# A third PSUM bank for the scores of the row maxima, and another bank for the turned maxima, in a fused attention kernel on one core

### What is the reference?

```python
def emha(x, wr, br, wqkv, we, be):                 # one layer; x: columns after layer norm
    xr = jnp.einsum('bdn,ed->ben', x, wr) + br[None, :, None]
    t = xr.transpose(0, 2, 1)
    q, k, v = jnp.split(t @ wqkv.T, 3, axis=-1)    # E = 144, 8 heads of 18
    n = n_tok // SF                                # 4096 // 4 = 1024
    q, k, v = (rs(q), rs(k), rs(v))                # (b, 8, 4, n, 18)
    attn = jax.nn.softmax(jnp.einsum('bhsnd,bhsmd->bhsnm', q, k) * SCALE, axis=-1)
    o = jnp.einsum('bhsnm,bhsmd->bhsnd', attn, v)
    ...
    return jnp.einsum('ben,fe->bfn', o, we) + be[None, :, None]
...
for wr, br, wqkv, we, be in (layer 1, layer 2, layer 3):
    cols = unfold(t)
    t = fold(emha(layernorm_cols(cols, ln_g, ln_b), wr, br, wqkv, we, be) + cols)
```

### What was edited?

`two` gets a third bank and `misc` is now that bank; the main loop's `p1` takes the three banks in turn (`p1_bank`), and waits for the maximum of the tile three before it instead of two before it. The scores of the first head, computed ahead of the loop (`alone`), keep two banks. The maxima's parts are turned in the last 64 words of `aux[1]`, or of `wsum` ahead of the loop; `turn_c` of the first kind is issued one q later, and has waits for the other users of `aux[1]`. Lines that are empty are left out of the diff.

```diff
--- before.py
+++ after.py
@@ -206,10 +206,13 @@
         def bank(name):
             return ctx.enter_context(nc.psum_tensor(name, [P, BANK], F32))
         score = [bank("score0"), bank("score1")]
-        two = ctx.enter_context(nc.psum_tensor("two", [P, 2, BANK], F32))
+        two = ctx.enter_context(nc.psum_tensor("two", [P, 3, BANK], F32))
         wsum = bank("wsum")
-        misc = bank("misc")
+        misc = two[:, 2, :]
         aux = [bank("aux0"), bank("aux1")]
+        turned, turned_alone = (t[:, BANK - P // 2:BANK].bitcast(BF16) for t in (aux[1], wsum))
         consts_in = sem("consts_in")
         setup_dve = sem("setup_dve")
@@ -326,6 +329,11 @@
         pro_stat, pro_rstd = misc, wsum[:, :]
         gbank = [score[0][:, :], score[1][:, :]]
+        def p1_bank(k, par, alone):
+            return two[:, k % 2 if alone else (k + par) % 3, :]
         block = ctx.enter_context(nc.Block())
@@ -718,11 +726,17 @@
                 if part == 3:
                     last.then_inc(fold_ready, 1)
-            def p1(n, par, s, q, i):
+            def p1(n, par, s, q, i, alone=False, second=False):
                 tile = slice(s * SPAN + q * P, s * SPAN + (q + 1) * P)
-                pe.wait_ge(max_done, FAR + 64 * n + 2 * (8 * s + q) + i - 1)
-                mm(two[:, i, :], Q6[0:PROD, par, tile],
+                k = 2 * (8 * s + q) + i
+                if alone or (par == 0 and k < 2):
+                    pe.wait_ge(max_done, FAR + 64 * n + k - 1)
+                elif second and k < 3:
+                    pe.wait_ge(max_done, FAR + 64 * n)
+                else:
+                    pe.wait_ge(max_done, FAR + 64 * n + k - 2)
+                mm(p1_bank(k, par, alone), Q6[0:PROD, par, tile],
                    K6[0:PROD, par, s * SPAN + i * BANK:s * SPAN + (i + 1) * BANK],
                    start=True, stop=True).then_inc(p1_ready, 1)
@@ -745,11 +759,11 @@
                               Pt[:, kt % 4, j * QB:(j + 1) * QB], start=(kt == 0), stop=(kt == KT - 1))
                 last.then_inc(pv_done, 1)
-            def turn_c(n, half):
+            def turn_c(n, half, alone=False):
                 pe.wait_ge(c_step, START + 5 * (2 * n + half + 1))
                 pe.wait_ge(ct_ready, START + 2 * n + half)
-                pe.transpose(misc[:, BANK - P // 2:BANK].bitcast(BF16),
+                pe.transpose(turned_alone if alone else turned,
                              cparts[:, half, :, :].rearrange("p a k -> p (a k)"), identb[:, :]).then_inc(tr_ready, 1)
             def project_alone(g, par, first=None):
@@ -763,7 +777,8 @@
                     if t == 1:
                         spread_rstd(g, pro_rstd)
                         if first == 1:
-                            turn_c(0, 0)
+                            pe.wait_ge(rstd_done, START + g + 1)
+                            turn_c(0, 0, alone=True)
                 if first != 1:
                     for j in range(4):
                         stats(g + 1, pro_stat, j)
@@ -778,7 +793,7 @@
                 if k % KT == 0:
                     pe.wait_ge(qk_in[0][k // KT], START + 96)
                 for half in range(2):
-                    p1(0, 0, k // KT, k % KT, half)
+                    p1(0, 0, k // KT, k % KT, half, alone=True)
             for j in range(4):
                 stats(0, pro_stat, j)
@@ -802,7 +817,7 @@
                         q = KT * s + i
                         for half in range(2):
                             if nxt:
-                                p1(n + 1, 1 - par, s, i, half)
+                                p1(n + 1, 1 - par, s, i, half, second=first)
                             p2(n, par, s, i, half)
                             if half == 0 and i % 2 and i >= 3:
                                 pv(n, s, i - 3)
@@ -812,17 +827,24 @@
                                 pv(n - (0 if s else 1), (s - 1) % SPLIT, KT - 1)
                             if half == 0 and post and par == 0 and q in fold_slots:
                                 fold(p, fold_slots.index(q), 2 * g - 1 if pre else 2 * UN, p + 1)
-                        if i == 3 and s == 0:
+                        if pre and 1 <= q < 5:
+                            stats(g, aux[1], q - 1)
+                        if i == 4 and s == 0:
+                            if not pre:
+                                pe.wait_ge(vt_used, START + 2 * UN)
                             turn_c(n, 1)
                         if i == 3 and s == 2 and nxt:
+                            if pre:
+                                pe.wait_ge(qn_ready, START + 4 * g + 2)
                             turn_c(n + 1, 0)
                         if pre:
-                            if 1 <= q < 5:
-                                stats(g, aux[1], q - 1)
                             if q == 12:
+                                pe.wait_ge(ct_ready, START + 2 * n + 2)
                                 spread_rstd(g, aux[1][:, :])
                             if q in qkv_slots:
                                 k = qkv_slots.index(q)
+                                if k == 9:
+                                    pe.wait_ge(ct_ready, START + 2 * n + 3)
                                 qkv(g, par, k // 3, k % 3, folded, g - LEAD + 2)
                             if q in (27, 28):
                                 turn_v(g, q - 27)
@@ -1128,9 +1150,10 @@
                                          in1=parts[:, t, 0, :], op0=ALU.add,
                                          op1=ALU.subtract).then_inc(r_ready, 1)
-            def row_max(n, s, q, i):
+            def row_max(n, par, s, q, i, alone=False):
                 dve.wait_ge(p1_ready, FAR + 64 * n + 2 * (8 * s + q) + i + 1)
-                dve.tensor_reduce(mxs[:, s // 2, i, (s % 2) * 8 + q:(s % 2) * 8 + q + 1], two[:, i, :],
+                dve.tensor_reduce(mxs[:, s // 2, i, (s % 2) * 8 + q:(s % 2) * 8 + q + 1],
+                                  p1_bank(2 * (8 * s + q) + i, par, alone),
                                   AX_X, ALU.max).then_inc(max_done, 1)
             def split_c(n, half, step):
@@ -1151,10 +1174,10 @@
                     op = dve.tensor_tensor(cparts[:, half, 2, :], cres[:, :], cparts[:, half, 1, :], ALU.subtract)
                 op.then_inc(c_step, 1)
-            def take_c(n, half):
+            def take_c(n, half, alone=False):
                 dve.wait_ge(tr_ready, START + 2 * n + half + 1)
                 dve.wait_ge(c_stored[half], START + 48 * n)
-                dve.tensor_copy(cT[:, half, :], misc[0:48, BANK - P // 2:BANK].bitcast(BF16)).then_inc(ct_ready, 1)
+                dve.tensor_copy(cT[:, half, :], (turned_alone if alone else turned)[0:48, :]).then_inc(ct_ready, 1)
             def invert_den(m):
@@ -1179,7 +1202,7 @@
                     if t == 1:
                         scale(g, 0)
                         if first == 1:
-                            take_c(0, 0)
+                            take_c(0, 0, alone=True)
                     if t:
                         scale(g, t)
                         residue(g, t - 1)
@@ -1193,7 +1216,7 @@
             def first_maxima(k, tiles):
                 for tile in range(k, k + tiles):
                     for half in range(2):
-                        row_max(0, tile // KT, tile % KT, half)
+                        row_max(0, 0, tile // KT, tile % KT, half, alone=True)
             for k in range(13):
                 inverse_std(0, k, pro_stat)
@@ -1211,12 +1234,12 @@
                         for half in range(2):
                             h = 2 * i + half
                             if nxt:
-                                row_max(n + 1, s, i, half)
+                                row_max(n + 1, 1 - par, s, i, half)
                             if h < 5 and s == 0:
                                 split_c(n, 1, h)
                             if h < 5 and s == 2 and nxt:
                                 split_c(n + 1, 0, h)
-                            if h == 7 and s == 0:
+                            if h == 9 and s == 0:
                                 take_c(n, 1)
                             if h == 7 and s == 2 and nxt:
                                 take_c(n + 1, 0)
```

### What did one profiled run look like?

How to read it: one execution, slowest core, us unless ns; L and a number is a source line. 1 busy time by engine, 2 the same in 40 slices (tenths; PEclk the granted TensorE clock), 3 DMA queues, 4 the chain that set the end, 5 groups by cost and what they waited for, 6 DMA issues and landing times.

```text
span 8054.3 us, 186127 instructions
## 1 busy us (share of the span) xinstructions
PE 7516.7 (93%) x52148; PEld 3131.6 (39%) x52148; DVE 4990.4 (62%) x9805; ACT 4027.7 (50%) x7374; POOL 1521.3 (19%) x1509
## 2 busy tenths in 40 slices
PE   3899989999999999999999999999999999589999
PEld 1334334444444444444444444444444333233333
DVE  3577766777677777767776767676777676022222
ACT  0156655656566666656565656565656666000000
POOL 0211212222222222222122222222222100100000
PEclk9799999999999999999999999999999999599999
DMA  3212222222222222222222222222222121211100
GB/s 72 61 53 59 62 69 68 75 69 73 73 67 77 62 77 67 77 68 78 65 77 68 77 68 78 65 78 68 76 68 73 54 60 47 51 31 30 31 18 4
DMA packets 493064, 502.51 MB, mean 62 GB/s; under 512 B 248064, under 2 KB 374640, under 8 KB 491972
## 3 DMA queue, kind: packets, MB, share of 16 engines
q1 hardware_dynamic: 492340, 492.67, 23.0%
HBM read 351.86 MB, written 138.27 MB: 61 GB/s over the span
## 4 chain that ended last, share of the span: by engine, by line
PE 83%; DVE 10%; issue 4%; DMA 1%; SPq 1%; DVEq 0%; POOL 0%; ACT 0%; ACTq 0%; POOLq 0%
PE wsum L744 19%; PE two L725 18%; PE aux L689 12%; PE score L733 11%; PE score L880 8%; DVE mxs L1133 8%; PE aux L716 5%; PE aux L664 2%; PE two L866 1%; PE misc L889 1%; PE aux L674 1%; PE aux L701 1%; PE aux L700 1%; DVE qn L1121 1%; PE wsum L873 1%
## 5 line engine op out<-in xcount | busy, mean ns | idle before, releaser
L1133 DVE TENSOR_REDUCE mxs<-two 128x1 f32<-128x512 f32 x6144 | 4060.0, 686 | 1875.2 <-PE two L725 1862.2
L942 ACT ACTIVATE Pt<-score 128x512 f32<-128x512 f32 x6144 | 3525.2, 598 | 2492.1 <-PE score L733 2388.1
L725 PE MATMUL two<-K,Q 108*128 108x512 bf16 x6144 | 2371.8, 387 | 198.6 <-DVE mxs L1133 69.4
L733 PE MATMUL score<-Q,K 111*128 111x512 bf16 x6144 | 2339.3, 381 | 9.8 <-ACT Pt L942 8.3
L744 PE MATMUL wsum<-Pt,Vh 128*32 128x256 f32 x24576 | 1649.2, 386 | 4.0 <-issue 3.9
L725 PEld LDWEIGHTS two<-K,Q 108*128 108x128 bf16 x6144 | 617.1, 100 | 2074.0 <-DVE mxs L1133 1643.2
L689 PE MATMUL aux<-T3c,wc 96*108 96x512 f32 x2304 | 1195.6, 606 | 20.9 <-DVE qn L1121 15.8
L744 PEld LDWEIGHTS wsum<-Pt,Vh 128*32 128x32 f32 x24576 | 641.9, 109 | 860.6 <-issue 485.3
L733 PEld LDWEIGHTS score<-Q,K 111*128 111x128 bf16 x6144 | 597.8, 97 | 486.3 <-ACT Pt L942 243.1
L1301 POOL COPY Vh<-Vall 128x144 f32 (+1 forms) x384 | 117.3, 306 | 3437.6 <-PE wsum L744 3437.3
L880 PE MATMUL score<-Vall,w2s 96*128 x1536 | 674.2, 595 | 0.0
(11 more groups left out here) (122 smaller groups left out, 3359.2 us busy)
## 6 DMA issues: line engine op xcount, KB each, us to landing
qkp<-parts SPq DMA_DIRECT2D x192, 324.0 KB
wc<-wc_all SPq DMA_DIRECT2D x87, 486.0 KB
Q<-qkp SPq DMA_DIRECT2D x384, 108.0 KB
K<-qkp SPq DMA_DIRECT2D x384, 108.0 KB
OPc<-o_pad SPq DMA_DIRECT2D x48, 742.5 KB
Rb<-rden_pad SPq DMA_DIRECT2D x192, 185.6 KB
o_pad<-On SPq DMA_DIRECT2D x1536, 20.6 KB
Q<-qkp SPq DMA_DIRECT2D x384, 72.0 KB
```

The costliest lines, as they stand in the source:

```text
L725: mm(two[:, i, :], Q6[0:PROD, par, tile], K6[0:PROD, par, s * SPAN + i * BANK:s * SPAN + (i + 1) * BANK], start=True, stop=True).then_inc( ...
L733: mm(score[i][:, :], K6[:, par, tile], Q6[:, par, s * SPAN + i * BANK:s * SPAN + (i + 1) * BANK], start=True, stop=True).then_inc(p2_ready, 1)
L942: act.activation(Pt[:, kt % 4, i * BANK:(i + 1) * BANK], score[i][:, :], ACT.Exp, scale=SCALE).then_inc(exp_done, 1)
L1133: dve.tensor_reduce(mxs[:, s // 2, i, (s % 2) * 8 + q:(s % 2) * 8 + q + 1], two[:, i, :], AX_X, ALU.max).then_inc(max_done, 1)
```

### How long did it take before?

| what | value |
|---|---|
| time, median of 3 runs (lowest to highest) | 8063.33 us (8055.35 to 8067.25) |
| profiled execution: its time / its span | 8056.11 us / 8054.3 us |
| PE busy / PEld busy | 7516.7 us (93%) / 3131.6 us (39%) |
| DVE busy | 4990.4 us (62%) |
| ACT busy | 4027.7 us (50%) |
| POOL busy | 1521.3 us (19%) |
| mean granted clock of TensorE | 0.976 of full speed; 1.00 from 2000 to 6300 us |

### What happened to the run time?

New time over old: 0.9751, so faster.

| | before | after |
|---|---|---|
| time, median of 4 runs (lowest to highest) | 8061.99 us (8055.35 to 8067.25) | 7861.94 us (7857.43 to 7866.35) |
| ratio, 95% interval | | 0.9751 (0.9739 to 0.9763) |
| profiled execution: time / span | 8056.11 / 8054.3 us | 7863.49 / 7861.5 us |
| mean granted clock of TensorE | 0.976 | 0.975 |

What follows compares the result with a forecast made beforehand. TensorE, held at its own tiles by two banks, bounds the main loop. Gains of 0.75, 0.3, 0.3 and 0.6 make some 1.9 us a step, taken as 1.5; over 95 steps 140 us, so 7,920 us, range 7,850 to 8,005.

Steps and rivals of the forecast that it cites:

- TensorE sets the pace and is held at its own tiles, although VectorE and ScalarE have idle time: Main loop: with two banks p1 needs the maximum of the tile two before; a hold of 0.29 us, then about 0.24.
- What the bank frees at p1 comes back in part at p2: Groups of four tiles: p2 keeps two banks and waits for exponentials, so only 0.15 us of 0.53 is gained.
- 0.15 us gained in a group with nothing between its tiles, five such groups: Fourth p2 starts at about 5961.40 instead of 5961.55; about five of sixteen groups a step, 0.75 us.
- without a gap: Near 5960 us: four exponentials run gapless from 5960.12 for 2.44 us, so the second ends near 5961.34.
- 0.3 us for three groups with a projection on one side, 0.3 for three with small extras: Per step: three groups beside a projection gain some 0.09 us each, three with small extras 0.1 each.
- 0.6 us, once a step, where VectorE scales a projection with none left for TensorE: p1 starts 0.96 us after the p2 before it, held by 0.75; the third bank absorbs perhaps 0.6.
- As gains at one tile are partly lost at a later wait for ScalarE, I take 1.5: Whole step: the summed gain of some 1.9 us is cut to 1.5 for losses at later ScalarE waits.
- All steps taken as alike: Main loop: the same 1.5 us gain applied to each of 95 steps, 140 us in all.
- The turns in aux[1] add nothing on the path: Moved turns: their added waits should, by program order, be met when TensorE comes to them.
- the rival of 8,110 us: Turn or its copy stops one engine for the other, 1 us or more twice a step; chance of slower 0.05.

### Why was the prediction right, and where its sizes were off?

The main cause of the 200 us: p1, the matmul for the scores of which VectorE takes the maxima, no longer waits for the maximum of the tile two before it but for that of the tile three before. TensorE was held at p1 by 4.00 us in a step of 68.16, and is held by 0.29 now. With all of the change kept but this wait put back, the kernel took 8064.4 us, a ratio of 0.9996 (0.9986 to 1.0005) to the kernel before. With two banks as before and each maximum over half the columns, the time was 7886.81 us, and a step gained 1.53 us without the bank, against 1.99 with it. (p2 is the matmul for the scores that ScalarE takes the exponentials of; a group is what lies between two bursts of pv, four tiles of p1 and four of p2 in turn.)

**TensorE sets the pace and is held at its own tiles, although VectorE and ScalarE have idle time.** Right. VectorE was idle for 38% of the span and had 10% of the chain of work that ended last all the same: an engine with time to spare held another through the number of buffers between them. The Trainium skill says so of the cure, in "Perfetto Trace Analysis", Matmuls: "Independent matmul groups should rotate through different PSUM banks so the ACT/DVE evacuation of one overlaps the next group's matmuls". This case agrees, and adds that two banks were not enough here: 2.07 us from the first p1 to the fourth p2 of a group with two, 1.78 with three.

**What the bank frees at p1 comes back in part at p2.** Right, and large: p2, whose two banks ScalarE reads for the exponentials, held TensorE by 0.38 us a step before and by 2.10 after. With each exponential over half its columns the kernel with three banks took 7678.5 us, 183 less; the same edit took 10 us (ratio 0.9989) from the kernel before, where the waits at p1 came first.

**0.15 us gained in a group with nothing between its tiles, five such groups.** The size was off by a factor of two: such a group gained 0.28 us. The failed reading is that of the four exponentials "without a gap" in 2.44 us, taken as 0.61 us each and as ScalarE's own rate. It was p2's rate: the third and the fourth exponential had been started by p2 matmuls that were themselves held at p1. The rate shows where exponentials are fed: three in the kernel after last 1.68 us, two in the kernel before 1.08, at 0.60 for one, which is 0.54 and 0.48 from start to start; the first two of those three start 0.50 apart. So the second of a group ends 1.10 us after the first begins, not 1.22, which by the same sum would have given a gain of 0.27 us. A pair of the kernel before, in its timeline (start, length), from which the rate is read as 1.08 less 0.60:

```profile
3210.72 1.08 ACT L942 ACTIVATE Pt<-score 128x512 f32<-128x512 f32 x2 [0.94 <-PE score L733]
```

The Trainium skill, in "ScalarE: Activation LUTs", What ACT_TABLE_LOAD costs, gives 186 ns + 0.833 ns an element for an ACTIVATE with immediate scale and bias, and an overlap of about 93 ns between two that follow each other. For 512 elements that makes an estimated 612 ns for one and 519 from start to start. The traces show a little less, 598 and 480 to 500 ns, and what is said above goes by the traces.

The number of such groups was off the other way. Two gained 0.28 us each (q = 6 and 8), the one at the step's border 0.20, and that at q = 30 nothing: it gained 0.25 and lost 0.25 at q = 31. There ScalarE copies values (0.40 us) between two exponentials. Copy and fourth p2 of that group, before and then after:

```profile
3219.58 0.40 ACT L935 ACTIVATE Vall<-aux 128x288 f32 x1
...
3220.53 0.39 PE L733 MATMUL score<-Q,K 111*128 111x512 bf16 x1
```

```profile
3142.14 0.40 ACT L957 ACTIVATE Vall<-aux 128x288 f32 x1
...
3143.09 0.39 PE L747 MATMUL score<-Q,K 111*128 111x512 bf16 x1 [0.18 <-ACT Pt L964]
```

The fourth p2 starts 0.95 us after the copy in both kernels, so ScalarE held it there with two banks for p1 already. The last steps have no such copy. In five of them q = 30 gained its 0.25 us and q = 31 lost 0.04 only; in the others q = 31 has a longer wait of another kind, in both kernels. No run took the copy away alone. The two errors, size and number, cancel by luck: 0.75 us a step forecast, 0.76 measured.

**0.3 us for three groups with a projection on one side, 0.3 for three with small extras.** The first was 0.37. Of the second almost nothing came: 0.04 net over q = 1 to 5 and 16 to 18, of which the moved turn and not the bank has 0.05 (it shows with the old wait too). Stats and the fold lie between the tiles there.

**0.6 us, once a step, where VectorE scales a projection with none left for TensorE.** The mechanism was right, the size too small: 0.80 (q = 26 gained 0.85 and q = 27 gave 0.05 back), 40% of the gain of a step. With that scaling cut to 64 columns the kernel with two banks gained 40 us (8067.12 to 8027.16, ratio 0.9948), and the kernel with three banks none (7871.79 us, with the same length of step).

**"As gains at one tile are partly lost at a later wait for ScalarE, I take 1.5" instead of 1.9.** This step failed, and is most of the 60 us. The loss within a group was already in the terms, and beyond it the later tiles gave back 0.05 us here and there and 0.25 at one place: the gain of a step was 1.99 us. 1.9 over 95 steps would have been 180 us, and 7,883. The pv matmuls that follow each group last 1.07 us, in which ScalarE catches up: behind the groups at q = 6 and 8 only 0.04 us was given back. That the undiscounted 1.9 came so near to 1.99 is luck in part: 0.26 us too much for the small extras stand against 0.07 and 0.20 too little at the projections and at the scaling.

**All steps taken as alike.** The last ten, of which nine have no projections, gained 2.93 us each, 9 us more in all than at 1.99: with no projection to hide the wait, almost every group gains, most of them 0.21 us net.

**The turns in aux[1] add nothing on the path.** Right: with the turns moved and the old wait the time was 8064.4 us, that of the kernel before, so the rival of 8,110 us, by which the turn or its copy stops one engine for the other, did not come about.

### What carries over to other kernels?

Where two engines hand tiles over through two banks and one of them also does other work in between (a copy, a scaling, a burst of matmuls), count the holds by the distance between matmul starts, not by busy shares: here VectorE, 62% busy, held TensorE, 93% busy, for 6% of a step. Before such a wait is taken away, look which wait comes next and price it by the next engine's rate when it is fed, not by the spacing at which it was seen to run, as that may be the first wait's own. Add each place's net gain once; a discount on top needs a reason that the rows show.

### What did the runs show of the hardware beside that?

Consecutive exponentials of 128 x 512 from PSUM last 598 ns each and start 0.48 to 0.50 us apart when fed (two in 1.08 us), so a row that merges four of them hides whether they were fed. Maxima of 128 x 512 that follow each other unhindered start about 0.60 us apart (three in 1.88 us, with 0.69 for one); a maximum over 256 columns takes 0.42 us. The granted clock did not react to the denser matmuls: 1.00 from 2000 to 5600 us before and after, with TensorE's busy share in the page at 93% and 95%.

One instruction of VectorE became longer though nothing in it changed: the residue of a projection (`SCALAR_TENSOR_TENSOR resid<-qn,cq,parts`), 792 ns in the mean before and 885 after. In the main loop it takes 740 ns unless GpSimd is in its 5.2 us multiplication `OPc<-OPc,Rb`; beside that it lasted up to 2.9 us before and 3.5 after, and ended 0.55 to 0.62 us after GpSimd's instruction did, in all 19 cases before and all 34 after. At q = 15 it was over 1 us long in 12 of 64 middle steps before and in 26 after. Every hold at q = 16 in the kernel before lies behind one of these 12. With three banks none is left at q = 16; behind the five of 3.0 to 3.5 us, q = 17 took 0.1 to 0.6 us longer. The other schedule brings the two instructions together more often; no run moved one of them alone.
